# Input transfers in six paced parts, a first centring from float32r parts, and a new order of work, in a convolution and window-attention kernel

## The chip, the cores and the metric

The kernel runs on the 8 cores of one Trainium2 chip, as one program on each core with its own images and no traffic between cores. The metric is the device time of the slowest core, in microseconds (us). Each core has TensorE (matmuls; its weight loads run beside them), VectorE, ScalarE and GpSimd, and SyncE, which here only issues transfers. In the rows they are PE and PEld, DVE, ACT, POOL and SP.

## The reference, cut to what matters

The input x is 32 images of 56 x 56 positions with 128 channels, float32. Two layers follow each other:

```python
x = depthwise_conv3x3(x, kernel_without_its_centre_tap) + x     # SAME padding
# Swin block: windows of 7 x 7, shift 3, 8 heads of 16 channels
shortcut = x
y = layernorm(x) * norm1_w + norm1_b
win = windows(roll(y, (-3, -3)))                                 # 64 windows of 49 tokens an image
q, k, v = split(win @ qkv_w.T)
attn = softmax(q @ k.T * 16 ** -0.5 + bias(cpb network) + mask)
x = shortcut + unroll(unwindows((attn @ v) @ proj_w.T + proj_b))
z = layernorm(x) * norm2_w + norm2_b
x = x + gelu(z @ fc1_w.T + fc1_b) @ fc2_w.T + fc2_b              # 128 -> 512 -> 128
```

## The kernel before, in words

Each core has 4 images. Channels lie on the 128 partitions, positions on the free axis. The host lays the input out already rolled and in three copies, one for each horizontal offset (`dx`) of the convolution, so that every tap of the convolution reads a contiguous run. A strip is one row of 8 windows, 7 x 56 = 392 positions (`TOK`); a core has 32 strips. Two strips are a couple: SyncE loads the input of a couple with one transfer (`load_x`) into one of two buffers of `x_in`, and VectorE convolves both strips at once, with eight taps (`tap_0` to `tap_7`, each a multiply and add of 784 elements a partition). The last couple of an image has two more rows (896 elements) and its last tap in two instructions. The result is `x0`, kept for eight strips.

A strip then goes through these stages:

- centring of the first layer norm on TensorE (`centre_1`, a product with the matrix I - 1/128), square (ScalarE), variance (TensorE), logarithm and exponential for the reciprocal root (ScalarE), `normalise_1` on VectorE into `y`;
- `y` is split in two float32r parts: ScalarE rounds it (`high_1`), GpSimd subtracts the rounded value from `y` (`low_1`). The products q and k take three float32r matmuls each, v and the rest are float32;
- scores of all 8 windows and heads into four banks of PSUM (`ps_s`, banks 0 to 3), the table of bias and mask added by VectorE (`add_table`, the scores leave PSUM here), maxima (VectorE), shift by the maximum (GpSimd), exponential (ScalarE), sums and their reciprocals (VectorE), the product with the reciprocal (GpSimd, `probabilities_0` and `_1`), each in two halves;
- transposes of the probabilities on TensorE, copied out by ScalarE (`copy_prob_t_0`, `_1`), probabilities by v, `attention` copy, projection, `residual_1` into `x1`;
- the second layer norm in the same way, z split into float32r parts (`high_2`, `low_2`), four blocks of `fc1` with three float32r matmuls each, four Gelus, four products of `fc2`, `residual_2` into `y_out`, and one store a strip from one of two buffers.

All of this is a software pipeline written out by hand: each engine has a `step(t)` that names its operations in the order in which they run, with the strip as a number relative to 2t, and every engine runs 21 steps. A step handles two strips, in different stages. An engine takes its instructions in order, so an operation that waits holds up all that is named after it. Between engines there are counting semaphores only; `after(engine, semaphore, n)` waits until an operation has been done for the first n strips, most often so that a bank of PSUM can be written again. `BANK` gives the bank of each matmul for even and odd strips. ScalarE loads a table of functions twice a step (`gelu_set`, `log_exp_set`).

SyncE's step before is one load, for the couple whose buffer has come free (`conv_done`), and two stores. VectorE waits in `tap_0` for the whole couple.

## Time and profile before

| | |
|---|---|
| median of three runs | 516.77 us (513.03 to 521.47) |
| the profiled execution's own time | 520.18 us |
| its span on the slowest core (core 7) | 518.4 us |
| spans of the eight cores | 507.0 to 518.4 us |
| busy share on core 7 | PE 92%, PEld 68%, DVE 84%, ACT 80%, POOL 58% |
| moved by DMA | 31.43 MB, 61 GB/s on average |

The span runs from the first to the last instruction of one core; the execution's own time is a little longer. The busy share is an average over the fill of the pipeline, its steady steps and its drain. "Issue" in the chain is time in which an engine waited for nothing that the profile shows. The granted clock is TensorE's, as a share of full speed.

### The profile page before, as it was taken

To read this page: it belongs to the slowest core of one execution; us is meant where nothing else is said; L and a number is where in the kernel's file an instruction comes from. 1 tells how busy PE (TensorE), PEld (TensorE's weight loads), DVE (VectorE), ACT (ScalarE), POOL (GpSimd) and SP (SyncE) were. 2 spreads that over 40 slices of the span, in tenths; PEclk is the share of its full clock that TensorE was granted. 3 is DMA by queue.
4 is the path that set the end of the run, shared out by engine and by line. 5 is a ranking of instruction groups with operands and counts; after the bars stand their busy time and mean duration, and the time that the engine had idled before them with its cause. 6 is when DMAs were issued, how large, how long until landed. Compare 5 with 4: busy or idle time off the path is not lost.

```text
span 518.4 us, 15716 instructions; the slowest of 8 cores (507.0 to 518.4 us)
## 1 busy us (share of the span) xinstructions
PE 475.4 (92%) x6860; PEld 353.2 (68%) x6860; DVE 432.9 (84%) x559; ACT 414.8 (80%) x718; POOL 302.9 (58%) x208
## 2 busy tenths in 40 slices
PE   6475789998999999799999969999999999999997
PEld 6254567675676777577776747777776777787755
DVE  6989899898689899688989868998989899656531
ACT  3146689797698989589898949989897989898964
POOL 4017766868366766456676645666676676564710
PEclk9587899999899999989999999999999999999999
DMA  7370300404003030300304030120203000000001
GB/s 175 90 275 2 107 3 1 126 17 123 17 17 123 17 125 17 123 19 22 117 4 138 17 123 19 56 85 20 107 17 137 17 18 17 18 18 19 15 18 46
DMA packets 12690, 31.43 MB, mean 61 GB/s; under 512 B 1563, under 2 KB 6606, under 8 KB 12622
## 3 DMA queue, kind: packets, MB, share of 16 engines
q1 hardware_dynamic: 12622, 30.44, 18.2%
q8 instruction: 54, 0.88, 0.7%
q14 instruction: 14, 0.11, 0.1%
HBM read 23.93 MB, written 6.43 MB: 59 GB/s over the span
## 4 chain that ended last, share of the span: by engine, by line
PE 79%; DVE 9%; issue 5%; POOL 3%; DMA 1%; ACT 1%; SPq 0%; DVEq 0%; POOLq 0%
PE ps_all L944 10%; PE ps_all L993 5%; PE ps_all L934 5%; PE ps_all L1039 5%; PE ps_all L1098 5%; PE ps_all L1051 5%; PE ps_all L1055 4%; PE ps_all L1105 4%; PE ps_all L1101 4%; PE ps_all L1047 4%; PE ps_all L1109 4%; PE ps_all L964 3%; DVE acc L705 3%; PE ps_all L955 3%; DMA x_in<-in_x 1%
## 5 line engine op out<-in xcount | busy, mean ns | idle before, releaser
L705 DVE SCALAR_TENSOR_TENSOR acc<-x_in,columns_sb,acc 128x784 f32<-128x784 f32 (+2 forms) x102 | 119.7, 1174 | 0.8
L373 POOL TENSOR_TENSOR soft<-soft,neg_max 128x784 f32<-128x784 f32 x32 | 57.3, 1791 | 47.5 <-DVE neg_max L797 47.5
L364 POOL TENSOR_TENSOR y_r<-y,y_r 128x392 fp32r<-128x392 f32 x32 | 35.5, 1110 | 75.7 <-ACT y_r L473 75.5
L390 POOL TENSOR_TENSOR z_r<-z,z_r 128x392 fp32r<-128x392 f32 x32 | 32.9, 1029 | 54.7 <-ACT z_r L539 54.7
L380 POOL TENSOR_TENSOR prob<-soft,inv_den 128x784 f32<-128x784 f32 x32 | 58.2, 1819 | 9.1 <-DVE inv_den L818 9.1
L944 PEld LDWEIGHTS ps_all<-late_sb,prob 113*128 113x128 f32 x512 | 53.3, 143 | 14.7 <-issue 10.7
L944 PE MATMUL ps_all<-late_sb,prob 113*128 113x113 f32 x512 | 59.7, 266 | 2.7 <-DVE soft L786 2.7
L786 DVE TENSOR_TENSOR soft<-ps_all,table 128x1568 f32<-128x1568 f32 x32 | 56.5, 1765 | 5.6 <-PE ps_all L934 5.3
L385 POOL TENSOR_TENSOR prob<-soft,inv_den 128x784 f32<-128x784 f32 x32 | 56.9, 1777 | 6.9 <-DVE inv_den L823 6.9
L368 POOL TENSOR_TENSOR soft<-soft,neg_max 128x784 f32<-128x784 f32 x32 | 48.7, 1523 | 3.6 <-DVE neg_max L793 3.6
L521 ACT ACTIVATE attn<-ps_all 128x392 f32<-128x392 f32 x32 | 17.0, 532 | 40.6 <-PE ps_all L1039 40.6
L993 PEld LDWEIGHTS ps_all<-wv,y 128*49 128x49 f32 x1024 | 32.1, 131 | 18.4 <-issue 11.2
L993 PE MATMUL ps_all<-wv,y 128*49 128x64 f32 x1024 | 34.9, 229 | 7.9 <-DVE y L770 5.9
L934 PEld LDWEIGHTS ps_all<-k,q 32*49 32x49 f32 (+1 forms) x2048 | 26.7, 119 | 20.9 <-ACT k L487 12.6
L1039 PE MATMUL ps_all<-prob_t,v 128*32 128x49 f32 x2048 | 30.9, 210 | 10.1 <-issue 9.5
L1039 PEld LDWEIGHTS ps_all<-prob_t,v 128*32 128x32 f32 x2048 | 25.8, 110 | 17.9 <-issue 14.1
L830 DVE SCALAR_TENSOR_TENSOR x<-ps_all,b_proj,x 128x392 f32<-128x392 f32 x32 | 19.9, 621 | 20.7 <-PE ps_all L1047 20.2
L934 PE MATMUL ps_all<-k,q 32*49 32x98 f32 (+1 forms) x2048 | 33.4, 254 | 3.2 <-ACT k L487 3.2
L811 DVE TENSOR_REDUCE den<-soft 128x16 f32<-128x784 f32 x32 | 30.7, 959 | 2.1 <-ACT soft L505 2.1
L793 DVE TENSOR_REDUCE neg_max<-soft 128x16 f32<-128x784 f32 x32 | 30.1, 942 | 2.6 <-POOL soft L368 2.0
L1098 PE MATMUL ps_all<-gelu,late_sb 128*128 128x392 f32 x64 | 29.0, 535 | 3.4 <-issue 3.4
L806 DVE TENSOR_REDUCE den<-soft 128x16 f32<-128x784 f32 x32 | 30.8, 962 | 0.2
(147 smaller groups left out, 1300.6 us busy)
## 6 DMA issues: line engine op xcount, KB each, us to landing
x_in<-in_x SPq DMA_DIRECT2D x11, 1344.0 KB, 8.1
out_y<-y_out SPq DMA_DIRECT2D x32, 196.0 KB, 1.9
x_in<-in_x SPq DMA_DIRECT2D x4, 1512.0 KB, 8.1
x_in<-in_x SPq DMA_DIRECT2D x1, 756.0 KB, 7.4
late_sb<-in_late SPq DMA_DIRECT2D x1, 640.0 KB, 6.0
x_in<-in_x SPq DMA_DIRECT2D x1, 588.0 KB, 9.5
qkv_centre_sb<-in_qkv_centre SPq DMA_DIRECT2D x1, 256.0 KB, 8.0
wmask<-in_win_mask SPq DMA_DIRECT2D x1, 196.0 KB, 13.2
```

The lines of the kernel that those rows point to most:

```text
L364: pool.tensor_tensor(y_r[:, 1, :], y[:, n % 2, :], y_r[:, 0, :].bitcast(F32), ALU.subtract).then_inc(y_lo, 1)
L368: pool.tensor_tensor(half_of_soft(n, 0), half_of_soft(n, 0), per_row(neg_max, 0), ALU.add)\
L373: pool.tensor_tensor(half_of_soft(n, 1), half_of_soft(n, 1), per_row(neg_max, 1), ALU.add)\
L380: pool.tensor_tensor(prob[:, n % 2, 0 * ROWS_H:1 * ROWS_H, 0:N], half_of_soft(n, 0), per_row(inv_den, 0), ALU.mult).then_inc(prob_ready[0], 1)
L385: pool.tensor_tensor(prob[:, n % 2, 1 * ROWS_H:2 * ROWS_H, 0:N], half_of_soft(n, 1), per_row(inv_den, 1), ALU.mult).then_inc(prob_ready[1], 1)
L705: return dve.scalar_tensor_tensor(out=sums, in0=src(dy, dx), scalar=scale, in1=sums, op0=ALU.mult, op1=ALU.add)
L786: dve.tensor_tensor(soft[:, n % SOFTS, :, :], all_scores(), table[:, int(n % PER == PER - 1), :, :], ALU.add).then_inc(biased, 1)
L934: ins = pe.matmul(ps_s[64 * e:64 * e + queries, g, p * 2 * N:(p + 1) * 2 * N], q[at, n % 2, w * N:w * N + queries], k[at, n % 2, w, :, :]. ...
L944: ins = pe.transpose(to[:, p * 128:p * 128 + QUERIES], prob[0:QUERIES, n % 2, m:m + 2, :].rearrange("q e k -> q (e k)"), ident[0:QUERIES, ...
L993: ins = pe.matmul(bank("product_v", n)[64 * h:64 * h + N, w * 64:(w + 1) * 64], y[:, n % 2, w * N:(w + 1) * N], wv[:, h, :], start=True, s ...
L1039: ins = pe.matmul(bank("prob_by_v", n)[32 * g:32 * g + 32, w * N:(w + 1) * N], v[:, n % VS, w, 32 * g:32 * g + 32], prob_t[:, g, w // 2, w ...
L1098: pe.matmul(ps("fc2", n), wfc2[:, 0, :], gelu[:, n % GELUS, 0, :], start=True, stop=False)
```

## The change

The input of a couple, from the third couple on, is fetched in six parts: three offsets `dx`, each in a first piece of 8 rows and a second with the rest. The first part waits until the convolution of the couple two before has ended, as the whole load did; part k (1 to 5) waits for tap k - 1 of the couple just before. `y_out` has four buffers instead of two.

The first centring no longer multiplies x0 in float32. ScalarE rounds x0 into float32r (`high_0`), GpSimd subtracts to get the low part (`low_0`), and TensorE multiplies both with a float32r copy of the centring matrix, made once by ScalarE, into the same bank.

The orders of all five engines, the banks of PSUM and the waits that guard them are new. 23 steps are counted instead of 21.

The diff, cut to its core (of the new orders, TensorE's is shown whole and the others in part):

```diff
-BANK = {"centre_1": (7, 4), "variance_1": (4, 5), "product_q": (1, 5), "product_k": (1, 0), "product_v": (5, 1), ...
+OUT, PIECES = 4, 6
+BANK = {"centre_1": (0, 6), "variance_1": (1, 5), "product_q": (1, 2), "product_k": (6, 1), "product_v": (7, 7),
+        "transposes_0": (4, 6), "transposes_1": (2, 4), "prob_by_v": (3, 5), "projection": (6, 5),
+        "centre_2": (4, 3), "variance_2": (1, 2), "fc2": (7, 0), "fc1_0": (5, 5), "fc1_1": (2, 3),
+        "fc1_2": (3, 0), "fc1_3": (4, 4)}
...
+        x0_r = sb("x0_r", [C, 2, TOK], F32R)
+        centre_r = sb("centre_r", [C, C], F32R)
...
-        STEPS = COUPLES + 5
+        STEPS = COUPLES + 7
...
-            def load(u):
-                if u >= IN:
-                    sp.wait_ge(conv_done, 2 * (u - IN) + 2)
-                    load_x(u).then_inc(x_loaded[u % IN], 16)
+            def piece(u, part):
+                dx, half = part % 3, part // 3
+                load_x(u, *((0, WS + 1), (WS + 1, None))[half], slice(dx, dx + 1)).then_inc(x_loaded[u % IN], 16)
+            def first_piece(u):
+                if u >= IN:
+                    sp.wait_ge(conv_done, 2 * u - 2)
+                    piece(u, 0)
+            def next_piece(u, part):
+                if IN <= u < COUPLES:
+                    sp.wait_ge(tap_done[part - 1], 2 * u)
+                    piece(u, part)
...
             def step(t):
-                on_couple(load, t)
+                next_piece(t, 2)
+                on(store, 2 * t - 10)
+                next_piece(t, 3)
+                next_piece(t, 4)
+                next_piece(t, 5)
+                on_couple(first_piece, t + 1)
                 on(store, 2 * t - 9)
-                on(store, 2 * t - 8)
+                next_piece(t + 1, 1)
...
+            def low_0(n):
+                pool.wait_ge(x0_hi, n + 1)
+                pool.tensor_tensor(x0_r[:, 1, :], strip_x0(n), x0_r[:, 0, :].bitcast(F32), ALU.subtract).then_inc(x0_lo, 1)
...
+            act.activation(centre_r[:], centre, ACT.Copy).then_inc(centre_ready, 1)
...
+            def high_0(n):
+                act.wait_ge(conv_done, n + 1)
+                act.activation(x0_r[:, 0, :], strip_x0(n), ACT.Copy).then_inc(x0_hi, 1)
...
             def tap_0(u):
-                dve.wait_ge(x_loaded[u % IN], 16 * (u // IN + 1))
+                dve.wait_ge(x_loaded[u % IN], 16 + 16 * PIECES * (u // IN))
...
             def centre_1(n):
-                pe.wait_ge(conv_done, n + 1)
+                pe.wait_ge(x0_hi, n + 1)
                 if n % 2 == 0:
-                    after(pe, gelu_ready[3], n - 4)
+                    after(pe, biased, n - 1)
                 else:
-                    after(pe, gelu_ready[0], n - 4)
-                pe.matmul(ps("centre_1", n), centre, strip_x0(n), start=True, stop=True).then_inc(xc1_mm, 1)
+                    after(pe, k_odd_ready, n)
+                pe.matmul(ps("centre_1", n), centre_r[:], x0_r[:, 0, :], start=True, stop=False)
+                pe.wait_ge(x0_lo, n + 1)
+                pe.matmul(ps("centre_1", n), centre_r[:], x0_r[:, 1, :], start=False, stop=True).then_inc(xc1_mm, 1)
...
             def product_k(n):
+                pe.wait_ge(y_lo, n + 1)
                 if n % 2 == 0:
-                    pe.wait_ge(q_ready, n + 1)
+                    after(pe, x1_ready, n - 3)
                 else:
-                    after(pe, pt_ready[1], n - 2)
+                    after(pe, lnv1_ready, n + 2)
```

TensorE's order after the change, one step, with the strip as an offset to 2t:

```text
projection -6, scores -3, prob_by_v -5, product_k -2, centre_2 -6, projection -5, fc2_0 -7, variance_2 -6,
centre_2 -5, fc2_1 -7, fc2_2 -7, variance_2 -5, fc2_3 -7, product_v -2, fc1_3 -6, fc1_0 -6, product_q -2,
fc1_2 -6, fc1_1 -6, fc1_2 -5, centre_1 -1, fc1_3 -5, fc1_1 -5, fc1_0 -5, fc2_0 -6, scores -2, variance_1 -1,
fc2_1 -6, fc2_2 -6, centre_1 0, fc2_3 -6, transposes_2 -4, transposes_3 -4, transposes_0 -4, transposes_1 -4,
variance_1 0, transposes_0 -3, transposes_1 -3, prob_by_v -4, product_q -1, product_k -1, product_v -1,
transposes_2 -3, transposes_3 -3
```

VectorE's order after the change (the taps are those of couple t - 1, tap_0 that of couple t):

```text
maxima_1 -7, tap_1, add_table -6, inverses_0 -7, normalise_1 -5, residual_2 -10, tap_2, sums_1 -7, inverses_1 -7,
tap_3, maxima_1 -6, tap_4, normalise_1 -4, maxima_0 -6, tap_5, residual_1 -8, add_table -5, maxima_0 -5,
residual_1 -7, copy_v_odd -5, sums_0 -6, normalise_2 -8, tap_6, sums_1 -6, normalise_2 -7, tap_7, residual_2 -9,
inverses_0 -6, tap_0, copy_v_odd -4, inverses_1 -6, sums_0 -5
```

GpSimd's: low_0 -1, low_2 -5, probabilities_0 -4, probabilities_1 -4, low_0 0, shift_1 -3, probabilities_0 -3, low_1 -1, probabilities_1 -3, shift_1 -2, low_1 0, shift_0 -2, shift_0 -1, low_2 -4. ScalarE's has `high_0` of the odd strip between `exponentials_1` and `copy_v_even`, that of the even strip ahead of the last Gelu, and otherwise the operations of before in another order.

## Rows read from the trace of the kernel before

**Rows 1.** Spans and granted clock of the cores, the slowest and the quickest.

```profile
core 3: 507.0 us, clock 0.960
...
core 7: 518.4 us, clock 0.964
```

**Rows 2.** Stretches: length, busy PE, PEld, DVE, ACT, POOL, clock, DMA share, GB/s.

```profile
103.31:136.32 33.01, 29.61 (x425) 21.53 (x425) 27.97 (x34) 25.47 (x45) 22.14 (x15) 0.95 0.19 56
192.40:225.98 33.58, 29.74 (x425) 21.72 (x425) 27.89 (x35) 25.45 (x45) 19.21 (x13) 0.95 0.16 54
282.16:316.04 33.88, 29.38 (x425) 21.89 (x425) 26.01 (x34) 25.43 (x45) 19.41 (x13) 0.95 0.16 54
343.83:371.62 27.79, 27.79 (x426) 20.93 (x425) 25.77 (x33) 25.43 (x45) 18.38 (x13) 1.00 0.19 66
400.36:428.15 27.79, 27.79 (x425) 20.88 (x425) 26.07 (x33) 25.43 (x45) 18.54 (x12) 1.00 0.05 17
428.15:455.99 27.84, 27.84 (x425) 20.85 (x425) 22.59 (x30) 25.45 (x45) 18.30 (x13) 1.00 0.05 16
481.73:518.40 36.67, 32.42 (x260) 22.21 (x260) 11.68 (x20) 23.78 (x40) 10.47 (x9) 1.00 0.08 28
```

**Rows 3.** The chain that ended last: start, length, what.

```profile
214.70 3.84 issue
...
304.30 4.50 issue
```

**Rows 4.** Stretches around the second gap, columns as in rows 2.

```profile
214.70:216.00 1.30, 0.00 (x1) 0.00 (x0) 1.27 (x2) 0.00 (x0) 0.60 (x1) 1.00 1.02 408
216.00:218.50 2.50, 0.00 (x0) 0.00 (x0) 0.71 (x1) 0.00 (x0) 0.00 (x0) 1.00 0.19 73
219.70:223.00 3.30, 3.30 (x6) 1.71 (x6) 2.06 (x2) 2.01 (x4) 2.48 (x2) 0.50 0.02 5
```

**Rows 5.** SyncE's queue: start, time to issue, what.

```profile
210.00 0.55 SPq L295 DMA_DIRECT2D x_in<-in_x  x1
```

**Rows 6.** Transfers: count, KB each, median us from issue to landing.

```profile
x_in<-in_x SPq DMA_DIRECT2D x11, 1344.0 KB, 8.1
out_y<-y_out SPq DMA_DIRECT2D x32, 196.0 KB, 1.9
```

**Rows 7.** TensorE's timeline, products of 392 columns: start, modelled length, what.

```profile
323.89 0.34 PE L1091 MATMUL ps_all<-z_r,wfc_r 128*128 128x392 f32 x1
324.07 0.82 PE L955 MATMUL ps_all<-x,qkv_centre_sb 128*128 128x392 f32 x2
324.82 1.03 PE L934 MATMUL ps_all<-k,q 32*49 32x98 f32 x64
...
327.20 0.82 PE L955 MATMUL ps_all<-x,qkv_centre_sb 128*128 128x392 f32 x2
327.86 0.82 PE L1101 MATMUL ps_all<-gelu,late_sb 128*128 128x392 f32 x2
```

**Rows 8.** TensorE's timeline, projection of one strip and centring of the next.

```profile
363.49 0.84 PE L1047 MATMUL ps_all<-attn,late_sb 128*128 128x392 f32 x2
...
366.07 0.93 PE L1051 MATMUL ps_all<-x,qkv_centre_sb 128*128 128x392 f32 x2
```

**Rows 9.** Groups by line and form: count, busy us, mean ns, idle before.

```profile
L364 POOL TENSOR_TENSOR y_r<-y,y_r 128x392 fp32r<-128x392 f32 x32 | 35.5, 1110 | 75.7 <-ACT y_r L473 75.5
...
L515 ACT ACTIVATE prob_t<-ps_all 128x784 f32<-128x784 f32 x32 | 26.3, 821 | 0.0
...
L473 ACT ACTIVATE y_r<-y 128x392 fp32r<-128x392 f32 x32 | 16.7, 521 | 8.8 <-DVE y L770 8.7
```

**Rows 10.** Timelines of VectorE (two taps) and GpSimd (one subtraction).

```profile
357.39 1.03 DVE L705 SCALAR_TENSOR_TENSOR acc<-x_in,columns_sb,acc 128x784 f32<-128x784 f32 x1
...
368.20 1.50 POOL L368 TENSOR_TENSOR soft<-soft,neg_max 128x784 f32<-128x784 f32 x1
...
368.57 1.96 DVE L705 SCALAR_TENSOR_TENSOR acc<-x_in,columns_sb,acc 128x784 f32<-128x784 f32 x1
```

More of the change, by code:

```diff
@@ L180, in build @@
         x_loaded = [sem(f"x_loaded{n}") for n in range(IN)]
-        y_stored = [sem(f"y_stored{n}") for n in range(2)]
+        y_stored = [sem(f"y_stored{n}") for n in range(OUT)]
         tap_done = [sem(f"tap_done{n}") for n in range(len(TAPS) - 1)]
         conv_done = sem("conv_done")
+        x0_hi, x0_lo, centre_ready = sem("x0_hi"), sem("x0_lo"), sem("centre_ready")
         y_ready = sem("y_ready")
@@ L290, in _, with load_x @@
         def _(sp):
-            def load_x(u, first=0, last=None):
+            def load_x(u, first=0, last=None, dx=slice(0, 3)):
                 i, s = divmod(u, PAIRS)
@@ L294, in load_x @@
                 start = s * TWO * SIDE
-                return sp.dma_start(x_in[:, u % IN, :, first * SIDE:size], x[i, :, :, start + first * SIDE:start + size])
+                return sp.dma_start(x_in[:, u % IN, dx, first * SIDE:size],
+                                    x[i, :, dx, start + first * SIDE:start + size])
             sp.dma_start(pairs_sb[:], pairs).then_inc(pairs_in, 16)
@@ L508, in copy_prob_t_0 @@
                 act.wait_ge(pt_mm[1], n + 1)
+                if n % 2:
+                    after(act, pv_mm, n)
                 act.activation(prob_t[:, 0:2, :, :, :].rearrange("p g n e k -> p (g n e) k"),
@@ L571, in step @@
             def step(t):
+                on(copy_prob_t_0, 2 * t - 6)
+                on(log_1, 2 * t - 2)
+                on(root_1, 2 * t - 2)
                 on(copy_prob_t_0, 2 * t - 5)
+                on(copy_q, 2 * t - 3)
+                on(copy_k_even, 2 * t - 3)
+                on(attention, 2 * t - 6)
+                on(copy_k_odd, 2 * t - 3)
                 on(copy_prob_t_1, 2 * t - 5)
+                on(high_1, 2 * t - 2)
+                on(exponentials_1, 2 * t - 4)
+                on(high_0, 2 * t - 1)
@@ L783, in add_table @@
                 dve.wait_ge(s_mm, n + 1)
+                if n % 2 == 0:
+                    after(dve, prob_ready[1], n - 1)
                 if n == PER - 1:
@@ L987, in product_v @@
             def product_v(n):
-                pe.wait_ge(y_ready, n + 1)
-                if n % 2:
-                    pe.wait_ge(biased, n + 1)
+                if n % 2 == 0:
+                    after(pe, v_even_ready, n)
+                    after(pe, v_odd_ready, n)
+                else:
+                    after(pe, pt_ready[0], n - 1)
                 for w in range(PER):
@@ L997, in scores @@
             def scores(n):
+                pe.wait_ge(q_ready, n + 1)
                 pe.wait_ge(k_odd_ready, n + 1)
-                if n % 2:
-                    after(pe, pt_ready[0], n - 1)
+                if n % 2 == 0:
+                    after(pe, gelu_ready[1], n - 2)
+                else:
+                    after(pe, y_ready, n + 2)
                 for p in range(PAIRS):
@@ L1011, in transposes_0 @@
                 pe.wait_ge(prob_ready[0], n + 1)
+                if n % 2 == 0:
+                    after(pe, gelu_ready[3], n)
+                    after(pe, lnv1_ready, n + 4)
+                else:
+                    after(pe, y_ready, n + 3)
+                    after(pe, out_ready, n - 2)
                 transposes(n, 0, ps_all[:, BANK["transposes_0"][n % 2] + 0, :]).then_inc(pt_mm[0], 1)
@@ L1054, in variance_2 @@
                 pe.wait_ge(sq2_ready, n + 1)
+                if n % 2 == 0:
+                    after(pe, biased, n + 4)
                 pe.matmul(ps("variance_2", n), mean_w[:], sq2[:], start=True, stop=True).then_inc(var2_mm, 1)
@@ L1069, in fc1_1 @@
                 if n % 2:
-                    after(pe, gelu_ready[1], n)
+                    after(pe, gelu_ready[2], n)
                 pe.matmul(ps("fc1_1", n), wfc1_r[:, 0, 1 * C:2 * C], z_r[:, n % 2, 0, :], start=True, stop=False)
@@ L1087, in fc1_3 @@
                 pe.wait_ge(z_hi, n + 1)
+                if n % 2:
+                    after(pe, gelu_ready[3], n)
                 pe.matmul(ps("fc1_3", n), wfc1_r[:, 0, 3 * C:4 * C], z_r[:, n % 2, 0, :], start=True, stop=False)
@@ L1093, in fc2_0 @@
             def fc2_0(n):
+                pe.wait_ge(gelu_ready[0], n + 1)
                 if n % 2 == 0:
-                    after(pe, gelu_ready[1], n + 2)
+                    after(pe, v_odd_ready, n + 5)
                 else:
```

197 lines of the change are left out of this document (90 added, 107 removed).

## The prediction

> **What bounds the kernel now.** I read the views in this order: spans of the cores, stretches one step long, the chain that ended last, TensorE's timeline, then the other engines beside it. The slowest core takes 518.4 us and the quickest 507.0 [rows 1]; the reader should ask why equal programs differ by 11 us. The stretches answer it. In an ordinary step of two strips TensorE is busy for all of its 27.79 us, with VectorE at 25.77, ScalarE at 25.43 and GpSimd at 18.38 [rows 2]: TensorE is the bound, VectorE and ScalarE follow closely. Three steps take 33.01, 33.58 and 33.88 us for the same 425 matmuls [rows 2]. In each the chain names "issue", a piece in which TensorE waited for nothing that the profile shows, 3.84 us in the second and 4.50 in the third [rows 3].
>
> One such gap in detail: the input load of 1344 KB is issued at 210.00 [rows 5] and takes 8.1 us to land [rows 6]. At 214.70 TensorE stops while the DMA engines are full (share 1.02, 408 GB/s); it stays still in the next 2.5 us, when the share is down to 0.19, and afterwards runs at a granted clock of 0.50, the lower of its two levels, for the next 3.3 us [rows 4]. TensorE had been busy without pause up to the gap. So a step with a gap costs 5.2 to 6.1 us, idle time and half clock together. My reading is that TensorE's next block of instructions came late, queued behind the load. The stores of 196 KB land in 1.9 us [rows 6], two in each step, and none of the three gaps begins at one.
>
> The Trainium skill says otherwise ("Runtime: NRT & Kernel Launch", Instruction fetch mechanics): blocks are streamed ahead and the fetch is mostly hidden by the rate of issue. The rows show a gap with no other releaser, so by them this fetch is not hidden; by the page the gaps would have another cause and would stay, which is the first rival.
>
> The profiled run took 520.18 us, 1.78 more than its span and 3.4 more than the median of 516.77; the sum is made against 520.18.
>
> **The change part by part.**
>
> *Input in six parts.* From the third couple of strips on, each load becomes six of about 224 KB, each waiting on SyncE for one tap of the couple before. A part is 1.14 of a store (196 KB, 1.9 us), so a fetch behind one is held up for an estimated 2.2 us instead of 8.1, and the stores, two in each of the twelve steps counted below, caused no gap. I take all three gaps away: 5.22 + 5.79 + 6.09 = 17.10 us over a step of 27.79; at worst nothing goes. The last part waits for the fifth tap, and the first tap of the next couple stands behind three more taps and a dozen operations on VectorE. Behind each new wait on SyncE stand only stores and parts whose own events come later in VectorE's order, so it holds nobody up.
>
> *Centring from float32r parts.* Two full float32 products go from TensorE. One took 0.75 us from start to start (324.07 to 324.82), the other 0.66 (327.20 to 327.86); a float32r product takes 0.18 (323.89 to 324.07) [rows 7]. Each strip now needs two: 2 x 0.36 = 0.72 instead of 1.41, 0.69 saved in a step, and TensorE's floor becomes 27.79 - 0.69 = 27.10. ScalarE gets two roundings of the kind of L473 (0.52 us): 25.43 + 1.04 = 26.47. GpSimd gets two subtractions of the kind of L364 (1.11): 18.38 + 2.2 = 20.6 [rows 2, 9]. No sum passes 27.10, but ScalarE then has only 0.6 us to spare.
>
> *The new order, banks and waits.* It moves work and adds waits rather than work. The tightest place that I find lies at the turn of a step. The even strip's key product now waits at its head for the low part of y. ScalarE copies the last transposed probabilities (0.82), then rounds y (0.52), then GpSimd subtracts (1.11) [rows 9]: 2.45 us and three hand-overs, while TensorE covers it with projection, scores and probabilities by v, 363.49 to 366.07 in the trace of before, 2.58 us [rows 8]. Cover and chain are equal within the hand-overs; the cost is 0 to 0.4 a step, and everything queued behind the key product on TensorE shares it.
>
> *The port between VectorE and GpSimd.* A tap normally takes 1.03 us. The one at 368.57 took 1.96: GpSimd had begun a subtraction at 368.20 that ran until 369.70, and the tap ended some 0.85 us after it [rows 10]. So a tap and a GpSimd operation exclude each other, and a blocked tap costs VectorE up to 0.93 us. The Trainium skill agrees ("SBUF — State Buffer", Who interferes with whom): a VectorE instruction with two SBUF inputs and a GpSimd one that reads SBUF block each other entirely, whoever starts first going first. It speaks against this change, which gives GpSimd two more operations in each step.
>
> VectorE's 25.77 us contain one such block. One more makes 26.70, still under 27.10; two make 27.63; three 28.56. I take a step of 27.5, between one and two more, since the two added operations have eight taps to meet; the ends are 27.10 and 28.56. Steps in which the last couple of an image is convolved have VectorE at 26.07 instead of 25.77 [rows 2]: 0.3 more in three of the steps counted here.
>
> *Fill and drain.* Two taps (1.03 each, [rows 10]) now stand ahead of the first table addition, and VectorE is what the fill runs on: +2.1. The bounds are +0.7, if the shorter centring of two couples (2 x 0.69) counts there in full, and +4.9, if three more taps are blocked (3 x 0.93). The drain, 36.67 us with 32.42 of TensorE [rows 2], keeps its depth; I take 0, bounded by its 4.25 us of idle time either way. The two extra step counters at the end issue nothing.
>
> *Sum.* The stretches from 103.31 to 455.99 are twelve steps on end, of which the first and the last are shown with four between [rows 2]: 352.68 us, of which the three long ones are 100.47. After: 12 x 27.5 + 3 x 0.3 = 330.9, so -21.8. With +2.1 for the fill: 520.18 - 21.8 + 2.1 = 500.5 us. This stands 3.1% below the median. The cores should end closer together, since gaps are what set them apart.
>
> **Rivals.**
>
> *The gaps stay.* Parts of a load still delay the fetch, or its cause is another. For it: TensorE stays idle for 2.5 us after the DMA share has fallen, and traffic is now spread over most of the step. Against: no gap falls on a store. With all of it left, 500.5 + 17.1 = 517.6; with half, 509.
>
> *VectorE becomes the bound, and slower.* Mechanism: the port. The place is the table addition of the even strip: TensorE's centring of the next couple reuses a score bank and now waits for that addition, so a late VectorE stops TensorE at once. Twelve steps must pass 352.7 - 2.1 = 350.6, a step of 29.2; 25.77 + 0.93k passes it at k = 3.7. From four more blocked taps on the kernel is slower than before; at five, 30.42 a step, it takes 520.18 + 365.0 + 0.9 - 352.7 + 2.1 = 535.5. For it: GpSimd is then busy for 20.6 of 27.5 us, so a tap that comes at random finds it busy 3 times in 4. Against: at 18.38 of 27.79 it was 2 in 3, yet one tap of eight paid in full, since a tap that begins first makes GpSimd wait instead.
>
> *VectorE becomes the bound, mildly.* Three more blocked taps: 28.56 a step, 12 x 28.56 + 0.9 - 352.7 = -9.1, so 513.2.
>
> **How the numbers follow.** The forecast, 500.5, gets 0.65; its own range is 492 to 508, from 27.10 a step with the fill at +0.7 (494.3) and half of the drain's idle time gone, to 27.9 a step with the fill at +4.9. The gaps stay: 0.13. Mild: 0.15. Slower: 0.07. The range of 492 to 515 takes in the forecast, most of the mild case and half of the gaps. A measurement of this kernel tells about 2% from no change, 10.3 us: faster is below 506.4, slower above 527.1. Faster: nearly all of the forecast, 0.64. Slower: 0.07, the second rival. Within: 0.29, the mild case, the gaps and the forecast's bad end.
>
> **What would show it.** Right: no "issue" of 3 us on TensorE's lines in the chain, a granted clock of 1.00 in every step, spans of the cores within 3 us, steps of 27.1 to 27.9, centring products 0.18 apart. The port: taps of about 2 us and GpSimd operations over 2.2, counted in a step, and TensorE waiting for VectorE's table addition ahead of the centring. The turn of the step: TensorE waiting for GpSimd's y ahead of the key product. The prediction is wrong if gaps remain while the load is in parts, or if VectorE or ScalarE has no idle time left and TensorE has.

## The result, and the profile after

The changed kernel takes 515.07 us (median of 12 runs) beside 516.92 for the kernel before: a ratio of 0.9945, 95% interval 0.9918 to 0.9972. It is faster, by half a per cent where 3.1% was forecast. The profiled execution took 515.95 us with a span of 514.2 on its slowest core. In three of the experiments below (the loads issued later, in either kernel, and the second order of the fill) every execution of the kernel before, and some of the changed ones, were disturbed on part of the chip, so these have times of undisturbed executions and no ratio.

First the cores, as in [rows 1]:

```profile
core 2: 507.6 us, clock 0.959
core 3: 514.2 us, clock 0.950
```

Then the stretches of the slowest core, cut where VectorE starts the table addition of an even strip. The columns are those of [rows 2]: length, busy time of TensorE, its weight loads, VectorE, ScalarE and GpSimd, granted clock, DMA share, GB/s.

```profile
39.60:62.67 23.07, 13.24 (x212) 9.34 (x212) 21.49 (x26) 13.12 (x23) 15.25 (x10) 0.74 0.22 59
62.67:96.52 33.85, 28.22 (x409) 21.91 (x410) 29.05 (x32) 24.12 (x43) 23.64 (x17) 0.83 0.18 48
96.52:127.90 31.38, 29.23 (x425) 22.38 (x426) 26.48 (x33) 26.43 (x47) 23.96 (x17) 0.95 0.21 60
...
183.12:212.25 29.13, 27.76 (x425) 20.98 (x424) 26.38 (x33) 26.46 (x47) 20.69 (x15) 1.00 0.23 64
267.33:295.73 28.40, 27.71 (x425) 21.15 (x426) 26.85 (x32) 26.70 (x47) 20.73 (x15) 1.00 0.25 71
323.33:350.85 27.52, 27.52 (x425) 21.00 (x425) 25.73 (x32) 26.35 (x47) 20.32 (x15) 1.00 0.23 66
...
127.90:461.15 333.25, 331.19 (x5089) 252.18 (x5089) 301.75 (x377) 316.97 (x553) 244.14 (x169) 1.00 0.20 58
461.15:514.20 53.05, 47.94 (x542) 33.44 (x542) 22.41 (x33) 38.16 (x61) 19.89 (x15) 1.00 0.07 24
```

The same cuts of the kernel before, on its slowest core, 7:

```profile
34.28:57.27 22.99, 14.05 (x219) 9.44 (x219) 20.74 (x26) 15.30 (x25) 15.95 (x9) 0.85 0.19 67
57.27:85.17 27.90, 24.43 (x407) 19.04 (x408) 27.47 (x31) 22.90 (x42) 18.47 (x12) 0.94 0.17 50
85.17:113.63 28.46, 27.79 (x424) 20.56 (x424) 27.01 (x34) 25.09 (x44) 20.68 (x14) 1.00 0.24 65
...
113.63:465.84 352.21, 339.31 (x5089) 253.48 (x5088) 307.58 (x381) 305.05 (x529) 221.11 (x147) 0.99 0.17 56
465.84:518.40 52.56, 48.31 (x544) 33.32 (x544) 22.34 (x32) 37.11 (x62) 19.20 (x15) 1.00 0.07 24
```

These marks split the time into three. Up to strip 6's table addition (the fill) it takes 127.90 instead of 113.63, +14.27. The twelve steps behind it take 333.25 instead of 352.21, -18.96. The rest (the drain) takes 53.05 instead of 52.56, +0.49. The sum is -4.20, which is 514.2 less 518.4. So the gain came in the steps, and three quarters of it went in the fill. As the mean of the eight cores the three are +11.53, -12.64 and +0.48 us: the slowest core of before had three long gaps, the others fewer or shorter ones, and the mean core gained 0.63 us. The cores also did not end within 3 us of each other, as was forecast: their fills take from 122.84 to 127.90 us, and now it is these that set them apart.

In the steps, the ordinary one is now 27.52 us, TensorE busy throughout, where it was 27.79 [rows 2]. Of the gaps of [rows 3] one short one is left on this core; it is a piece of the chain that ended last (start, length, what):

```profile
195.87 1.37 issue
```

A part lands in 2.6 us, where 2.2 was estimated and a whole load takes 8.1 [rows 6] (count, KB each, us):

```profile
x_in<-in_x SPq DMA_DIRECT2D x72, 224.0 KB, 2.6
```

In the fill, two places stand out. On VectorE the first tap of the third couple waits 2.72 us for its parts, and the inner table (four instructions) and strip 0's table addition stand behind it (columns: start, length, what, and in brackets the idle time before it with its releaser):

```profile
32.91 1.03 DVE L735 SCALAR_TENSOR_TENSOR acc<-x_in,columns_sb 128x784 f32<-128x784 f32 x1 [2.72 <-DMA x_in<-in_x]
...
35.65 3.92 DVE L286 TENSOR_TENSOR table<-bias_q,wmask 128x392 f32<-128x392 f32 x4
39.60 1.79 DVE L821 TENSOR_TENSOR soft<-ps_all,table 128x1568 f32<-128x1568 f32 x1
```

On GpSimd two parts of the edge table now stand between one strip's low part of z and the next, with a low part of x0 behind them:

```profile
83.81 1.31 POOL L414 TENSOR_TENSOR z_r<-z,z_r 128x392 fp32r<-128x392 f32 x1 [1.92 <-ACT z_r L570]
85.08 2.98 POOL L286 TENSOR_TENSOR table<-bias_q,wmask 128x392 f32<-128x392 f32 x2
88.02 1.10 POOL L384 TENSOR_TENSOR x_r<-x,x_r 128x392 fp32r<-128x392 f32 x1
89.09 1.74 POOL L414 TENSOR_TENSOR z_r<-z,z_r 128x392 fp32r<-128x392 f32 x1
```

TensorE in the same microseconds:

```profile
90.88 0.45 PE L1128 MATMUL ps_all<-z_r,wfc_r 128*128 128x392 f32 x1 [2.77 <-POOL z_r L414]
91.16 0.34 PE L992 MATMUL ps_all<-x_r,centre_r 128*128 128x392 f32 x1
91.35 0.39 PE L994 MATMUL ps_all<-x_r,centre_r 128*128 128x392 f32 x1
91.54 0.53 PE L1136 MATMUL ps_all<-z_r,wfc_r 128*128 128x392 f32 x1
91.86 0.53 PE L1137 MATMUL ps_all<-z_r,wfc_r 128*128 128x392 f32 x1
```

It waits until the second low part is ready, and soon afterwards a product takes 0.32 us from start to start instead of 0.18: the lower of the two clock levels. The same happens at 116.5 to 122.4. The two centring products, 0.19 apart, are the ones that replaced those of [rows 7].

### The profile page after: what moved, and what is told of

Read it like the earlier page. It is cut to its first block, busy times and chain, and to the rows that moved or that the text cites. A ratio compares the mean times of both kernels' runs of the same rounds, so it can differ in the third digit from the quotient of the medians.

```text
span 514.2 us, 15965 instructions; the slowest of 8 cores (507.6 to 514.2 us)
## 1 busy us (share of the span) xinstructions
PE 474.1 (92%) x6860; PEld 359.2 (70%) x6860; DVE 433.4 (84%) x559; ACT 430.7 (84%) x751; POOL 338.8 (66%) x240
## 4 chain that ended last, share of the span: by engine, by line
PE 77%; POOL 5%; DVE 5%; ACT 4%; DMA 4%; issue 3%; SPq 2%; POOLq 0%; DVEq 0%; ACTq 0%
PE ps_all L979 9%; PE ps_all L1027 5%; PE ps_all L969 5%; PE ps_all L1081 5%; PE ps_all L998 4%; PE ps_all L1147 4%; PE ps_all L1087 4%; PE ps_all L1158 4%; PE ps_all L1154 4%; PE ps_all L1151 4%; PE ps_all L1091 4%; PE ps_all L1097 3%; PE ps_all L1015 2%; PE ps_all L1004 2%; PE ps_all L1136 1%
## 5 line engine op out<-in xcount | busy, mean ns | idle before, releaser
L738 DVE SCALAR_TENSOR_TENSOR acc<-x_in,columns_sb,acc 128x784 f32<-128x784 f32 (+2 forms) x102 | 112.1, 1099 | 1.2 <-issue 0.2
L388 POOL TENSOR_TENSOR y_r<-y,y_r 128x392 fp32r<-128x392 f32 x32 | 38.3, 1198 | 46.0 <-ACT y_r L504 45.9
L979 PEld LDWEIGHTS ps_all<-late_sb,prob 113*128 113x128 f32 x512 | 54.5, 145 | 11.5 <-issue 6.0
L409 POOL TENSOR_TENSOR prob<-soft,inv_den 128x784 f32<-128x784 f32 x32 | 57.0, 1782 | 5.6 <-DVE inv_den L858 5.5
L404 POOL TENSOR_TENSOR prob<-soft,inv_den 128x784 f32<-128x784 f32 x32 | 56.6, 1769 | 3.3 <-DVE inv_den L853 3.3
L384 POOL TENSOR_TENSOR x_r<-x,x_r 128x392 fp32r<-128x392 f32 x32 | 36.5, 1140 | 20.7 <-ACT x_r L488 20.7
L1027 PE MATMUL ps_all<-wv,y 128*49 128x64 f32 x1024 | 36.5, 225 | 2.6 <-DVE v L809 2.6
L542 ACT ACTIVATE prob_t<-ps_all 128x784 f32<-128x784 f32 x32 | 26.4, 826 | 9.9 <-PE ps_all L1081 9.3
L998 PE MATMUL ps_all<-sq,mean_w 128*128 128x392 f32 x64 | 30.6, 561 | 1.2 <-ACT sq L492 1.2
L1081 PE MATMUL ps_all<-prob_t,v 128*32 128x49 f32 x2048 | 29.8, 209 | 1.6 <-issue 1.4
```

The lines of the kernel that those rows point to most:

```text
L388: pool.tensor_tensor(y_r[:, 1, :], y[:, n % 2, :], y_r[:, 0, :].bitcast(F32), ALU.subtract).then_inc(y_lo, 1)
L404: pool.tensor_tensor(prob[:, n % 2, 0 * ROWS_H:1 * ROWS_H, 0:N], half_of_soft(n, 0), per_row(inv_den, 0), ALU.mult).then_inc(prob_ready[0], 1)
L409: pool.tensor_tensor(prob[:, n % 2, 1 * ROWS_H:2 * ROWS_H, 0:N], half_of_soft(n, 1), per_row(inv_den, 1), ALU.mult).then_inc(prob_ready[1], 1)
L738: return dve.scalar_tensor_tensor(out=sums, in0=src(dy, dx), scalar=scale, in1=sums, op0=ALU.mult, op1=ALU.add)
L979: ins = pe.transpose(to[:, p * 128:p * 128 + QUERIES], prob[0:QUERIES, n % 2, m:m + 2, :].rearrange("q e k -> q (e k)"), ident[0:QUERIES, ...
L998: pe.matmul(ps("variance_1", n), mean_w[:], sq1[:], start=True, stop=True).then_inc(var1_mm, 1)
```

## The experiments

My theory after the result: the steps went as forecast and the order of work in the fill took the gain. Rivals: the new order is simply deeper and fills slowly whatever stands where; or GpSimd's added work at the port is what costs; and, for the gaps, that something other than the parts removed them.

### The fill: edge table and inner table

*a1_edge.* All four parts of the edge table earlier on GpSimd.

```diff
                 on(low_0, 2 * t)
+                if t == 1:
...
+                    for p in range(PAIRS):
+                        add_mask(pool, 1, p).then_inc(edge_table_ready, 1)
...
-                if FIRST_EDGE <= t < FIRST_EDGE + 2:
...
-                    for p in range(2):
-                        add_mask(pool, 1, 2 * (t - FIRST_EDGE) + p).then_inc(edge_table_ready, 1)
```

> The changed kernel with one thing moved: GpSimd builds all four parts of the edge table in its second step counter, behind the low part of strip 2's convolution, and no longer two each behind its third and fourth. Theory (the gain was lost in the fill, by order): the two stops of TensorE at 86.5 to 90.9 and 118.6 to 122.4, each of which ends at the third GELU product's wait for the low part of z and is followed by half clock, go away; the steps at 62.67 and 96.52, now 33.85 and 31.38 us, become about 31 and 28; in all 5 to 7 us, 515 becomes 508 to 510. The table additions themselves now contend with VectorE's at about 37 to 43 us, which may give back 1 us. Rival one (the new order is deeper, and a deeper order fills more slowly whatever stands where): the stops move to another wait and the time stays within 1.5 us, 513.5 to 515. Rival two (GpSimd's added subtractions at the shared port make the fill slow): the same, 513.5 to 515, and VectorE's taps of about 2 us stay as many.

Measured: 510.95 us, ratio to before 0.9864 (0.9835 to 0.9893). The two steps of 33.85 and 31.38 us became these, on core 3:

```profile
65.59:94.65 29.06, 26.21 (x411) 20.27 (x412) 27.07 (x31) 24.28 (x44) 21.14 (x15) 0.89 0.18 49
94.65:122.17 27.52, 27.00 (x424) 20.57 (x423) 25.82 (x33) 25.77 (x46) 20.34 (x15) 1.00 0.23 67
```

They lost 4.79 and 3.86 us, more than expected, and TensorE's waits for the low part of z (the third matmul of an `fc1` block) fell from 5.9 us in total to 0.9. Strip 0's table addition went from 39.60 to 42.14: the edge table now meets VectorE's work there, and the four instructions of the inner table take 5.68 us instead of 3.92. So strip 6's comes 5.73 earlier on core 3 (122.17 against 127.90), 3.77 earlier on the mean of the cores, and the median is 4.1 lower. Both rivals gave no more than 1.5.

*a2_inner.* The inner table ahead of the tap that waits.

```diff
 def add_table(n):
     if n == 0:
-        inner_table()
...
+                if t == 2:
+                    inner_table()
                 on_later_couple(tap_0, t)
```

> The changed kernel with one thing moved: VectorE builds the inner table ahead of the first tap of the third couple, in the 2.72 us in which it waits for that couple's parts, and no longer ahead of the first table addition. Theory (order in the fill): the first table addition starts at about 36.4 instead of 39.6, all that follows in the fill is 2.5 to 3.2 us earlier, 515 becomes 512 to 512.5. Rival (what ends last there is the chain of strip 0 through the low part of y and the scores, or the two GpSimd table stops alone): the addition starts earlier but the first output does not, and the time stays within 1 us, 514 to 515.

Measured: 513.79 us, ratio 0.9921 (0.9892 to 0.995). On core 3 the first addition starts at 36.60 as expected, strip 6's at 123.90 instead of 127.90, but on the mean of the cores it starts only 0.57 earlier, and the median fell by 1.3, between the two theories.

*a3_both.* Both edits.

> The changed kernel with both moves, the edge table and the inner table. Theory: the two are in series, so they add: 8 to 10 us, the first output at about 91, and 515 becomes 505 to 507, 2% below the kernel before. Rival (deeper order): no more than 2 us in all, 513 to 515. If the sum is well below the two single effects, they cover each other.

Measured: 508.36 us, ratio 0.9813 (0.9783 to 0.9843). Together they are worth a little more than the sum (4.1 and 1.3 alone, 6.7 together). On core 3 strip 6's addition starts at 119.19 instead of 127.90, 8.71 earlier, and what follows takes 386.31 us, against 386.30 (333.25 + 53.05) in the changed kernel: the whole gain lies in the fill. On the mean of the cores strip 6's addition comes 5.60 earlier. The theory of order holds for these two, though the time stays above the expected 505 to 507. Against the kernel before, the fill is still longer. Core 5, the slowest:

```profile
37.30:62.81 25.51, 15.90 (x212) 11.36 (x212) 25.22 (x25) 14.28 (x25) 20.85 (x14) 0.67 0.24 62
62.81:92.20 29.39, 26.53 (x411) 20.34 (x412) 27.08 (x32) 24.30 (x44) 21.15 (x15) 0.88 0.19 49
92.20:119.70 27.50, 26.99 (x424) 20.55 (x423) 25.81 (x32) 25.80 (x46) 20.31 (x15) 1.00 0.23 67
```

Beside the three rows of before: the first addition comes 3.02 later, the next two stretches take 4.01 more, the third 0.96 less, +6.07. In the two stretches TensorE is busy for 42.43 us instead of 38.48 with 623 matmuls instead of 626, at granted clocks of 0.67 and 0.88 instead of 0.85 and 0.94; its idle time is the same (12.47 and 12.41). But TensorE is not what holds the first of these stretches: VectorE is busy for 25.22 of its 25.51 us, where it was 20.74 of 22.99 with one instruction more. Five of its taps there take 1.75 to 2.35 us, against 0.94 to 1.16 in the kernel before, and GpSimd is at work beside them. Core 5, first VectorE, two taps, then GpSimd, the edge table:

```profile
39.48 3.93 DVE L736 SCALAR_TENSOR_TENSOR acc<-x_in,columns_sb,acc 128x784 f32<-128x784 f32 x2
...
36.40 6.18 POOL L286 TENSOR_TENSOR table<-bias_q,wmask 128x392 f32<-128x392 f32 x4
```

Ahead of the first addition, too, the second of the two taps that now stand there takes 1.85 us. So two of the three pieces that are longer, 3.02 and 2.52 us of the 6.07, are VectorE's work and its blocked taps. These rows show it; no kernel here takes it away.

Three further kernels tried to get the rest of the fill back. *a7_fill*: strip 0's addition ahead of the third couple's first tap, and the edge table one part at a time.

```diff
+                edge(t, 0)
                 on(low_1, 2 * t)
...
+                edge(t, 1)
                 on(low_2, 2 * t - 4)
...
+                if t == 2:
+                    inner_table()
+                    add_table(0)
                 on_later_couple(tap_0, t)
```

> The changed kernel with the fill put in another order: the inner table and strip 0's table addition ahead of the first tap of the third couple, and the four parts of the edge table one at a time in GpSimd's third and fourth step counters, where it waited for 1.2 to 3.5 us. Theory (the fill's order, and blocked taps behind the edge table, hold what is still missing): against the kernel with both moves the first table addition starts at about 35.4 instead of 37.3, the stretch from there to strip 2's addition falls from 25.5 to about 23.5, and the time from 508.4 to 503 to 506. Rival (the fill is now held by the depth of the order, VectorE being busy there all the time whatever stands first): within 1.5 us of 508.4.

Measured: 508.88 us, ratio 0.9841 (0.9798 to 0.9885): the rival. The first addition came at 35.08 on core 3, but strip 2's at 62.14 (62.31 with both moves), since the taps came behind it:

```profile
35.08:62.14 27.06, 15.76 (x224) 10.92 (x224) 26.67 (x28) 14.43 (x26) 16.07 (x11) 0.75 0.26 67
```

VectorE is busy for 26.67 of 27.06 us there, for 20.74 of 22.99 in the kernel before.

*a9_fill2*: a3_both with strips 0's and 2's additions each ahead of the next couple's first two taps.

```diff
+                if t == 4:
+                    add_table(2)
+                    tap_0(3)
                 on_later_couple(tap_1, t - 1)
-                on(add_table, 2 * t - 6)
+                if t > 4:
+                    on(add_table, 2 * t - 6)
...
+                if t == 2:
+                    inner_table()
+                    add_table(0)
+                if t != 3:
+                    on_later_couple(tap_0, t)
```

> The changed kernel with both moves (edge table in GpSimd's second step counter, inner table ahead of the third couple's first tap) and, in the fill alone, strips 0's and 2's table additions each ahead of the next couple's first two taps, as in the kernel before. Theory (in the fill VectorE is the bound and TensorE's next centring waits for its table addition): strip 0's addition starts about 2 us earlier and strip 2's 3 to 4 us earlier than with both moves alone, 508.4 becomes 505 to 507. Rival (what is pulled ahead is paid back by the taps that now come later, as it was when the first addition alone was pulled ahead): 508 to 509.

Measured: 507.73 to 508.57 us in four executions; strip 6's addition at 119.86 on core 3. The rival again: paid back.

*a10_direct*: a3_both with the first centring of strips 0 to 5 in float32, without its parts.

```diff
+                if n < DIRECT:
+                    pe.matmul(ps("centre_1", n), centre, strip_x0(n), start=True, stop=True).then_inc(xc1_mm, 1)
+                    return
```

> The changed kernel with both moves, and with the first centring of strips 0 to 5 alone in float32 again, directly from the convolution's output; from strip 6 on it goes through the float32r parts. It asks what is left of the fill. With both moves strip 6's table addition starts at 119.2 on core 3, against 112.4 to 113.6 in the kernel before. Theory (in the fill the way of the centring through ScalarE and GpSimd, and the taps that GpSimd's subtractions block, cost what the float32r parts cannot give back there): that addition comes 2 to 4 us earlier, the twelve steps behind it stay at 333 us, and 508.4 becomes 504.5 to 506.5. Rival (VectorE's own work, two taps ahead of the table additions, is what is left): within 1 us of 508.4.

Measured: 508.83 us, ratio 0.9814 (0.9781 to 0.9847), strip 6's addition at 119.94 on core 3. The rival: the way through the parts is not what is left. In all four of these kernels (a3, a7, a9, a10) strip 2's addition starts at 60.9 to 63.3 us on every core, whichever operation stands first, and at 56.1 to 58.3 in the kernel before. That fits a VectorE that hardly pauses up to there.

### The centring

*a5_f32.* The changed kernel with the first centring in float32 throughout.

```diff
-                pe.matmul(ps("centre_1", n), centre_r[:], x0_r[:, 0, :], start=True, stop=False)
-                pe.wait_ge(x0_lo, n + 1)
-                pe.matmul(ps("centre_1", n), centre_r[:], x0_r[:, 1, :], start=False, stop=True).then_inc(xc1_mm, 1)
+                pe.matmul(ps("centre_1", n), centre, strip_x0(n), start=True, stop=True).then_inc(xc1_mm, 1)
...
-                on(high_0, 2 * t)
...
-                on(low_0, 2 * t)
```

> The changed kernel with the first centring in float32 again, without ScalarE's roundings and GpSimd's subtractions for it; parts, banks and orders stay changed. Theory (TensorE is the bound of the steady step, at 27.5): the step rises by 0.6 to 0.7 to about 28.2, 8 to 10 us in all, and the fill gives 1 to 3 us back, since the centring no longer waits for two more engines: 520 to 524. Rival (the two operations on GpSimd cost at the port what the shorter products save): the step stays within 0.2 of 27.5, and with the easier fill the time is 511 to 515.

Measured: 518.15 us, ratio 1.0009 (0.9978 to 1.0039). An ordinary step and the twelve steps, on core 3:

```profile
349.78:377.92 28.14, 28.14 (x425) 21.07 (x426) 25.81 (x33) 25.81 (x45) 19.16 (x13) 1.00 0.23 66
...
122.72:462.36 339.64, 337.93 (x5089) 252.86 (x5089) 302.20 (x377) 309.63 (x529) 227.30 (x145) 1.00 0.20 57
```

The parts of x0 are worth 0.62 us in an ordinary step (28.14 - 27.52) and 6.39 over the twelve (339.64 - 333.25). The fill is 5.18 shorter without them (122.72 against 127.90; 3.63 on the mean of the cores), more than expected; that is with the edge table still in the way, where GpSimd's low parts of x0 lengthen the queue. The time is 3.1 us longer, below the expected 520. One thing more is seen: without the parts the new order's step is 28.14, and the old order's 27.79 [rows 2], for the same 425 matmuls. The order by itself costs TensorE 0.35 us a step.

### The gaps

*b1_parts.* The kernel before with only the six paced parts.

```diff
-                    sp.wait_ge(conv_done, 2 * (u - IN) + 2)
-                    load_x(u).then_inc(x_loaded[u % IN], 16)
...
+                    sp.wait_ge(tap_done[part - 1], 2 * u)
+                    piece(u, part)
```

> The kernel before with the six paced parts alone; centring, banks, orders of the compute engines and the two output buffers stay as they were. Theory (TensorE's gaps come from the whole loads; the rest of the change costs it the fill): no gap of over 1.5 us is left on any core, the ordinary step stays at 27.8 us, the fill stays as before with the first output at about 91; the slowest core loses 10 to 15 us, 517 becomes 502 to 507, so this part alone beats the whole change. Rival one (the gaps have another cause and vanished by the new order): gaps of 3 to 4.5 us stay, 515 to 517. Rival two (parts hold up the first taps in this order, since each waits for a tap): gaps go, but VectorE waits for the input, and the ordinary step grows above 28.2; 507 to 512.

Measured: 507.48 us, ratio 0.9799 (0.9763 to 0.9835). The longest gap on any core is this one, on the slowest:

```profile
210.42 1.91 issue
```

The gap is longer than the 1.5 us expected and the time half a microsecond above 502 to 507, but neither rival's condition came: the long gaps are gone, the ordinary step stays at 27.79, below the 28.2 of the second, and the fill at 113.66 us on the mean of the cores (113.27 before). The theory holds in the order of before: the parts alone are worth nearly four times the whole change (2.0% against 0.55%).

*b2_burst.* The same six parts, issued one behind the other at the place of the whole load.

```diff
-                    load_x(u).then_inc(x_loaded[u % IN], 16)
+                    for part in range(PIECES):
+                        piece(u, part)
```

> The kernel before with each load in the same six parts, but all six issued one behind the other, where the whole load was issued. It tells size from pacing. If TensorE's gap comes from all the bytes that are queued ahead of its fetch, the queues are as full as before for about 8 us, gaps of 2.5 to 4.5 us stay, and the time is 514 to 519. If only the size of the transfer just ahead counts, gaps are 1 to 1.7 us as with paced parts, and the time is 506 to 509.

Measured: 518.61 us, ratio 1.0023 (0.999 to 1.0056). The gaps stay, up to 3.65 us; core 3:

```profile
211.96 3.00 issue
```

So it is the pacing, not the size of a transfer.

*a4_whole.* The changed kernel with whole loads.

```diff
-                next_piece(t, 2)
                 on(store, 2 * t - 10)
...
-                on_couple(first_piece, t + 1)
+                on_couple(load, t + 1)
                 on(store, 2 * t - 9)
-                next_piece(t + 1, 1)
```

> The changed kernel with whole loads of 1344 KB again, one for a couple of strips, issued where the first part was; centring, banks and orders stay changed. Theory (the loads make TensorE's gaps, whatever the order around them): gaps of 3 to 4.5 us come back, two or three on the slowest cores, with half clock behind them, and the time rises by what the parts alone saved in the kernel before, 8 to 12 us, from 515 to 523 to 527. Rival (the new order moved TensorE's work away from the gaps): no gap above 1.5 us, 514 to 516.

Measured: 514.61 us, ratio 0.9944 (0.9915 to 0.9973), no different from the changed kernel. My theory fell here: in the new order no long gap comes back. SyncE's queue on core 0, and the one gap there:

```profile
172.55 0.55 SPq L299 DMA_DIRECT2D x_in<-in_x  x1
...
201.71 0.55 SPq L299 DMA_DIRECT2D x_in<-in_x  x1
```

```profile
191.12 1.13 issue
```

The load of 172.55 has long landed (8.1 us in [rows 6]) when TensorE stops at 191.12, and the next one comes 10 us later. That gave a new theory: TensorE stops at certain places of its instructions, a little at each, and for long only if a load is under way just then. The next two kernels move the loads in time, and with them, on SyncE, only their place among the stores.

*b3_late.* The kernel before, whole loads, each waiting for the fifth tap of the couple before.

```diff
-                    sp.wait_ge(conv_done, 2 * (u - IN) + 2)
...
+                        sp.wait_ge(tap_done[4], 2 * u)
                     load_x(u).then_inc(x_loaded[u % IN], 16)
...
+                on(store, 2 * t - 10)
                 on_couple(load, t)
                 on(store, 2 * t - 9)
-                on(store, 2 * t - 8)
```

> The kernel before with its whole loads of 1344 KB, only issued later: each waits for the fifth tap of the couple before, which puts it at about 217.5 us on core 3, behind the place at 209.6 where TensorE stopped, and no longer at 205, ahead of it. Theory of coincidence (TensorE stops at certain places of its instructions, about 86 us apart, and stops for long only if a load is then under way): with the loads 12 us later none meets such a place, no gap is over 1.7 us, and the time is that of the kernel with paced parts, 505 to 509. Theory of size (a load of 1344 KB delays TensorE wherever it falls): gaps of 3 to 4.5 us stay, elsewhere, 514 to 519.

Measured: 506.17 us in the profiled execution, all cores between 500.7 and 503.9. The slowest, core 7: its queue, then the only gap of over 1 us behind the fill:

```profile
188.55 0.55 SPq L295 DMA_DIRECT2D x_in<-in_x  x1
...
218.09 0.55 SPq L295 DMA_DIRECT2D x_in<-in_x  x1
```

```profile
211.77 1.64 issue
```

*a8_late.* The mirror: a4_whole, each load waiting for the fourth tap (shown against a4_whole).

```diff
-                    sp.wait_ge(conv_done, 2 * (u - IN) + 2)
...
+                        sp.wait_ge(tap_done[3], 2 * u)
...
                 on(store, 2 * t - 10)
-                on_couple(load, t + 1)
+                on_couple(load, t)
                 on(store, 2 * t - 9)
```

> The mirror of that: the changed kernel with whole loads, each issued only after the fourth tap of the couple before, at about 185.5 us on core 0 and no longer at 172.6, so that it is under way where TensorE has its one gap, at 191. Theory of coincidence: that gap grows from 1.1 to 3 to 4.5 us on most cores, with half clock behind it, and another one may come at about 277; 514.6 becomes 517 to 521. Theory that the changed order of TensorE's work is immune: gaps stay at 1.1 us and the time at 514 to 516.

Measured: 522.95 to 524.05 us in three executions, a little above the expected 517 to 521. Core 3, the two loads that matter, then its gaps:

```profile
130.81 0.55 SPq L299 DMA_DIRECT2D x_in<-in_x  x1
...
191.05 0.55 SPq L299 DMA_DIRECT2D x_in<-in_x  x1
```

```profile
136.35 3.05 issue
196.71 3.78 issue
```

Every core has a gap of 2.0 to 3.1 us at 135 to 138 and one of 2.0 to 3.8 at 193 to 198, each 5.5 to 5.7 us behind the issue of a load (4.7 in the kernel before: 210.00 and 214.70 in [rows 5] and [rows 3]). Two cores have a third one of 2.1 at about 340; the other loads of the same kernel cause none over 0.9 us. The other steps stay within 1 us of those of a4_whole, so the later loads hold up nothing else. Coincidence is shown in both directions.

What is late there is in the trace, too. Each core has a queue of transfers of the kind "instruction" (q8), 54 packets of 16 KB. At the gap of [rows 4] TensorE stopped in the middle of 64 equal products, while the packets under way were the input's; one packet of q8 ran from 216.31 to 217.23, and TensorE went on at 218.54. The last six of these products, and the packets between 216.3 and 217.23 (queue, kind: packets, MB, share of 16 engines):

```profile
218.54 0.29 PE L1039 MATMUL ps_all<-prob_t,v 128*32 128x49 f32 x6 [3.84 <-issue]
...
q8 instruction: 1, 0.02, 6.2%
```

In the two kernels and the five of this section, all 83 stops of over 0.9 us behind the fill that nothing else released end 1.2 to 1.6 us after a packet of q8. Where no load was under way, or paced parts, the packet had begun 0.6 to 1.7 us ahead of the stop; where a whole load was, or six parts in a row, as late as 2.1 us behind it. The places are fixed, too: the stops of over 2 us in the order of before come behind 1,478, 2,740, 4,002 or 5,264 matmuls, whichever the core, and those in the new order behind 1,471, 2,349 or 4,479. So TensorE waits there for a block of its instructions that comes late. Not every load under way makes a long stop (1.08 and 1.20 us on core 4 of the kernel before), and no row shows when a packet was asked for, or why these few of the 54 come too late.

## Why the prediction was wrong

**The fill is the step that failed.** The prediction put it at +2.1, between +0.7 and +4.9; it measured +14.27 on the slowest cores and +11.53 as the mean of the eight. It counted the two taps ahead of the first table addition and at most three taps blocked at the port. It did not follow GpSimd's queue through the fill, where the edge table keeps its old step counters but now stands between the low parts that TensorE's products wait for, nor the wait of the first tap of the third couple for parts that are issued late in the fill. Moving the two gave back 8.71 us of it on core 3 and 5.60 on the mean (a3_both). The parts by themselves are not the cause: in the old order they leave the fill as it was (b1_parts). Of the 6 that remain, 3.02 stand ahead of the first addition, where the two taps are, and 2.52 behind it, where VectorE hardly pauses and five taps are blocked: there the prediction's term was right in kind and too small. Three attempts did not move these; that they come from two taps and from the port rests on the rows alone, and why the remaining half microsecond is there stays open.

**The gaps.** The forecast of -17.10 came almost true (one of 1.37 us is left), but partly by luck. The reading that a block of TensorE's instructions came late was right. The parts remove the long gaps in the old order (b1_parts); in the new one whole loads miss TensorE's stops anyway (a4_whole). "Size of the transfer ahead" was the wrong model, "under way at that moment" is the right one (b2_burst, b3_late, a8_late). The Trainium skill ("Runtime: NRT & Kernel Launch", Instruction fetch mechanics) calls the crossing of a block mostly hidden. The runs agree where no load is under way, with stops of 1.7 us at most in the steps, and differ where one is, with up to 4.50 [rows 3].

**The steady step.** Forecast 27.5, measured 27.52, by luck: the way was another. The working was a floor of 27.10 plus one or two more blocked taps on VectorE. In fact TensorE is the bound, busy for all of it: 27.79, less 0.62 for the centring (0.69 was forecast), plus 0.35 for the order, which the prediction put at 0 to 0.4 for another reason. VectorE fell slightly, to 25.73. The turn of the step that was named, GpSimd's low part of y late for the key product, came once in twelve steps, a wait of 0.69 us at 280.77 in the step of 28.40 us that starts at 267.33.

**The port.** In the steps, the rivals in which VectorE becomes the bound went the other way; the mild one's 513.2 us lies near the measured time by chance, as its step of 28.56 did not come. Over the twelve steps VectorE is busy for 301.75 us instead of 307.58, though GpSimd has 22 operations more (two taps fewer lie between the marks). A middle tap (784 columns) takes, in the groups by line and form (count, busy us, mean ns), first after, then before:

```profile
L738 DVE SCALAR_TENSOR_TENSOR acc<-x_in,columns_sb,acc 128x784 f32<-128x784 f32 x66 | 74.0, 1122 | 0.8 <-issue 0.2
```

```profile
L705 DVE SCALAR_TENSOR_TENSOR acc<-x_in,columns_sb,acc 128x784 f32<-128x784 f32 x66 | 78.9, 1195 | 0.5
```

Fewer taps are held up for long: of the taps of 784 columns in the twelve steps one takes over 1.5 us instead of eight, while those of 1.3 to 1.4 us are 20 instead of eight. GpSimd is busy for 20.3 us of a step instead of 18.4, so its share of busy time did not decide this; a5_f32 has the new order without the two subtractions, and VectorE is busy there for 302.20 us, nearly the same: it is the order, that is, which operations meet.

**Sum.** Against the forecast of -21.8 + 2.1 + 0 the three terms are -18.96, +14.27 and +0.49. The steps missed by 2.8 (the remaining gap's step of 29.13 and the one of 28.40 hold 2.5 of it), the drain by 0.5, the fill by 12.2.

## What to carry to other kernels

When a change reorders a pipeline's steady step, walk each engine's queue through the first steps as well: what was built once in a free place there (a table, a set of weights) may now stand between two links of the chain. A long stop with no releaser that varies from core to core should first be held against the transfers under way; moving a load by a few microseconds can be worth as much as cutting it up (506.2 and 507.5 here, from 516.9), while the whole change with its fill mended in part gives 508.4 (a3_both); all three are some 2% faster than the kernel before.

## What the hardware showed that was not expected

TensorE's short stop also comes with the DMA engines at rest, and a stop can cost clock as well as time. First the gap of the changed kernel on core 3 and what follows it, then the first one of a8_late (columns as above):

```profile
195.87:197.24 1.37, 0.01 (x2) 0.01 (x2) 1.27 (x1) 0.46 (x1) 1.37 (x1) 1.00 0.00 0
197.24:200.50 3.26, 3.26 (x16) 2.22 (x17) 1.83 (x3) 2.74 (x5) 1.53 (x2) 1.00 0.02 5
```

```profile
136.35:139.40 3.05, 0.00 (x1) 0.00 (x1) 2.32 (x2) 0.81 (x2) 1.90 (x3) 0.99 0.44 169
139.40:142.70 3.30, 3.30 (x40) 2.65 (x41) 0.00 (x0) 1.21 (x2) 1.33 (x1) 0.50 0.02 5
```

Behind 1.37 us of rest the granted clock stays at 1.00; behind 3.05 it is 0.50, the lower level, for 3.3 us. The length of the stop does not settle it alone: one of 3.19 us on core 1 of the kernel before, at 214.35, was followed by 1.00 for the next 3.5 us, and one of 1.91 on core 0 of b1_parts by 0.59 on the mean of the next 4.2. So a load that meets a stop can cost twice, in the stop and in the half clock behind it.
